# Residual of output groups two to four: a copy on ScalarE and a sum on Pool instead of one sum on VectorE

### What does this kernel compute?

```python
x = x + attention(ctx, layernorm(x), mask, ...)      # 64 x 64 tokens, 128 wide, 8 heads
# feed-forward, with every operand rounded to FP4 in blocks of 16
xn = layernorm(x)
gate, y = fp4_linear(xn, w_gate), fp4_linear(xn, w_up)   # 128 -> 352
h = silu(gate) * y
x = x + fp4_linear(h, w_down)                            # 352 -> 128
```

### What was edited?

VectorE keeps the residual of groups zero and one. For groups two to four ScalarE copies the bank to the staging buffer ahead of its SiLU of step 20, 24 and 28, and Pool adds x at the end of its steps u = 10, 12 and 14. TensorE's first down matmul of groups three to seven now waits for as many copies as come before it.

```diff
-D_BY_ACT = (NG - 3, NG - 2)
+D_BY_ACT = range(2, NG - 1)
...
                 if u == UNITS + 1:
                     hq_first_tile()
-                    residual_sum(D_BY_ACT[0])
-                    residual_sum(D_BY_ACT[1])
+                    residual_sum(NG - 3)
+                    residual_sum(NG - 2)
...
                     xq_of(NG - 1)
+                if u % 2 == 0 and D_BY_ACT[0] <= u // 2 - 3 < NG - 3:
+                    residual_sum(u // 2 - 3)
...
-                if m >= NT and (m - LAG - 1) % TILES == 0 and (m - LAG - 1) // TILES - 1 in D_BY_ACT:
+                if (m - LAG - 1) % TILES == 0 and (m - LAG - 1) // TILES - 1 in D_BY_ACT:
                     down_evac((m - LAG - 1) // TILES - 1)
...
                     elif g - 1 in D_BY_ACT:
-                        pe.wait_ge(d_ok, 1)
+                        pe.wait_ge(d_ok, D_BY_ACT.index(g - 1) + 1)
```

### What did one profiled run look like?

One profiled execution on the slowest core, in us unless ns is written; L12 is line 12 of the kernel. 1 busy time (PEld: TensorE's weight loads), 2 busy tenths in 40 slices (PEclk: granted clock), 3 DMA queues, 4 the chain that ended last, 5 costly groups with the idle time before them and its releaser, 6 DMA issues.

```text
span 198.0 us, 5829 instructions
## 1 busy us (share of the span) xinstructions
PE 183.7 (93%) x2097; PEld 141.4 (71%) x2097; DVE 178.1 (90%) x391; ACT 131.9 (67%) x280; POOL 142.9 (72%) x209
## 2 busy tenths in 40 slices
PE   5989998999989999999997999689999998999884
PEld 5665775869739778597685876367777776778784
DVE  6559899999979999979979998999999989999981
ACT  3075998959777789698876945475566482665661
POOL 6360884578998795873928487797999975876791
PEclk9999999999999999999999999999999999999999
DMA  5899970400200000000000000000101010101005
GB/s 196 256 263 352 370 228 7 157 7 22 87 3 2 3 3 0 5 0 3 5 0 3 5 0 0 0 0 7 53 0 53 3 53 0 53 3 56 0 2 162
DMA packets 13699, 12.00 MB, mean 61 GB/s; under 512 B 790, under 2 KB 10590, under 8 KB 13670
## 3 DMA queue, kind: packets, MB, share of 16 engines
q1 hardware_dynamic: 13086, 11.23, 17.9%
q10 hardware_dynamic: 584, 0.39, 0.6%
HBM read 9.52 MB, written 2.10 MB: 59 GB/s over the span
## 4 chain that ended last, share of the span: by engine, by line
PE 47%; POOL 22%; DVE 14%; issue 12%; ACT 2%; POOLq 0%; DVEq 0%; ACTq 0%
PE bank L1055 6%; PE bank L1146 5%; POOL wq_y L395 5%; PE bank L1043 5%; POOL hq L410 3%; POOL xn L284 3%; PE bank L1114 3%; PE bank L1111 3%; PE bank L1126 3%; DVE den L735 3%; PE bank L1049 2%; PE a_pair L1006 2%; PE bank L1152 2%; PE bank L1018 2%; PE bank L992 2%
## 5 line engine op out<-in xcount | busy, mean ns | idle before, releaser
L1146 PE MATMUL bank<-wdT,hT 128*128 128x128 f32 x186 | 26.4, 278 | 1.7 <-issue 0.8
L1111 PE MATMUL bank<-guT,xqT 128*128 128x352 f32 x64 | 24.5, 464 | 1.8 <-DVE hh L865 1.8
L1146 PEld LDWEIGHTS bank<-wdT,hT 128*128 128x128 f32 x186 | 23.2, 191 | 3.1 <-issue 1.9
L1114 PE MATMUL bank<-guT,xqT 128*128 128x352 f32 x64 | 24.2, 459 | 0.0
L410 POOL TENSOR_TENSOR hq<-wq_u,sch 128x704 f32<-128x704 f32 x15 | 21.2, 1413 | 3.6 <-DVE wq_u L891 3.5
L395 POOL TENSOR_TENSOR wq_y<-hh,ivh 128x704 f32<-128x704 f32 x15 | 21.1, 1407 | 3.0 <-ACT ivh L630 2.3
L735 DVE TENSOR_REDUCE den<-prob 128x8 f32<-128x512 f32 x32 | 19.8, 664 | 0.0
L1055 PE MATMUL bank<-wsT,cT 128*128 128x128 f32 x128 | 17.0, 277 | 1.6 <-DVE q_m L709 1.6
L624 ACT COPY hT<-bank 128x384 f32<-128x384 f32 x32 | 15.2, 474 | 5.1 <-PE bank L1126 5.1
L1126 PEld LDWEIGHTS bank<-ident,hq 128*128 128x128 f32 x96 | 12.0, 141 | 7.4 <-issue 2.9
L1126 PE MATMUL bank<-ident,hq 128*128 128x128 f32 x96 | 15.9, 274 | 1.5 <-POOL hq L410 0.9
(11 more groups left out here) (138 smaller groups left out, 507.3 us busy)
## 6 DMA issues: line engine op xcount, KB each, us to landing
cT<-in_ctxT SPq DMA_DIRECT2D x8, 512.0 KB, 5.2
x_all<-in_x SPq DMA_DIRECT2D x8, 256.0 KB, 6.7
mask_bc<-in_mask_rows SPq DMA_DIRECT2D x8, 256.0 KB, 6.5
out_y<-mask_bc SPq DMA_DIRECT2D x7, 256.0 KB, 2.2
wsT<-in_WsT ACTq DMA_DIRECT2D x1, 256.0 KB, 4.9
out_y<-mask_bc SPq DMA_DIRECT2D x1, 192.0 KB, 2.0
w_all<-in_wg SPq DMA_DIRECT2D x1, 176.0 KB
w_all<-in_wu SPq DMA_DIRECT2D x1, 176.0 KB
```

What stands on the lines that cost most here:

```text
L1111: nc.tensor.matmul(gu_bank[2 * n % 3][:, 0:I], xqT[g % 2][:, t], guT[:, 0, :], start=True, stop=True).then_inc(pe_g, 1)
L1114: nc.tensor.matmul(gu_bank[(2 * n + 1) % 3][:, 0:I], xqT[g % 2][:, t], guT[:, 1, :], start=True, stop=True).then_inc(pe_u, 1)
L1146: last = nc.tensor.matmul(bank[:, j * P:(j + 1) * P], hT[n % 2][:, c, :], wdT[:, c, :], start=(c == 0), stop=(c == 2))
```

### How long did it take before?

| what | us |
|---|---|
| median of 3 runs | 200.22 |
| the profiled execution, its own time | 199.75 |
| its span in the profile | 198.0 |
| busy: TensorE matmul / VectorE | 183.7 / 178.1 |
| busy: Pool / ScalarE | 142.9 / 131.9 |
| from 157 to 167 us, of 10: TensorE / VectorE / Pool / ScalarE | 8.86 / 9.37 / 6.25 / 5.98 |
| from 167 to 186 us, of 19: TensorE / VectorE / Pool / ScalarE | 18.92 / 18.34 / 14.97 / 11.84 |
| from 186 us to the end, of 12: TensorE / VectorE / Pool / ScalarE | 8.16 / 7.02 / 7.42 / 5.50 |
| granted TensorE clock, whole span | 1.00 |

### Did it help?

Run time went up by 0.56%.

| | before | after |
|---|---|---|
| median, 17 runs each | 200.22 us | 201.47 us |
| ratio of the times, 95% interval | | 1.0056 (1.0042 to 1.0070) |
| the profiled execution, its own time | 199.75 us | 201.64 us |
| its span in the profile | 198.0 us | 198.9 us |
| busy: VectorE / ScalarE / Pool | 178.1 / 131.9 / 142.9 us | 177.2 / 133.7 / 146.7 us |

The kernel became 0.56% slower, which is 1.1 us (0.8 to 1.4 us) of 200.22 us.

What follows compares the result with a forecast made beforehand. TensorE was taken to bound the tile pipeline from about 167 to 186 us, ScalarE and VectorE just before. The terms 0.6 + 0.4 + 0.5 = 1.5 us, less a little slack, gave 201.5 us, range 200.2 to 202.6 us.

Steps and rivals of the forecast that it cites:

- Group two, plus 0.6 us: Near 159 us on ScalarE: the copy stands between absolute value and the SiLU VectorE waits for, plus 0.6 us.
- Group three, plus 0.4 us: At the down matmul of 169.27 us: ScalarE's copy, queued behind its absolute value, ends near 169.6 us, plus 0.4 us.
- Group four, no wait of TensorE: In the stretch TensorE limits: the copy should end before TensorE needs the bank, nothing won.
- Pool's sum near the end, plus 0.5 us: Before Pool's product at 185.32 us: group four's 1.39 us sum, partly absorbed by idle time, adds about 0.5 us.
- slack elsewhere: Place in the kernel not named: it would eat a little of the summed 1.5 us.
- The way to the other side, 199.3 us: From 157 to 167 us VectorE is the limit: 0.68 us off it pulls the pipeline forward, copies fit ScalarE's idle time.

### Why was the prediction right in time and wrong in one of its steps?

The prediction gave 201.5 us (200.2 to 202.6), and the kernel takes 201.47 us. The main cause of the loss is what it named: ScalarE's instructions stand in every trace in the order of the program, and of the three new copies of 0.59 us, group two's stands in front of a SiLU that VectorE waits for, and group three's ends after TensorE is ready for the bank. With two of the copies moved to earlier places of the same engine, and all else of the change kept, the stretch from the down matmul of tile 11 to that of tile 27 took 35.11 us, against 36.00 us with the change and 35.07 us before it. With the sums on Pool left out and the copies kept it took 35.94 us.

- **Group two, plus 0.6 us: right, 0.52 us.** The forecast was that the copy stands between an absolute value and the SiLU for which VectorE waits, and it does: the SiLU started 0.55 us later. With this group alone changed, the loss in its stretch was 0.53 us. VectorE's idle time before the SiLU's result grew from 0.46 to 1.45 us, as said.
- **Group three, plus 0.4 us: right, 0.34 us.** The forecast was that the down matmul waits for a copy that ends later than VectorE's sum did, and it does. With this group alone changed it was 0.33 us. The copy could start only at 169.50 us, behind an absolute value, and TensorE was idle for 0.42 us.
- **Group four, no wait of TensorE: right.** From tile 16 to tile 24 both kernels take 17.74 us. TensorE won nothing there, as said, but VectorE did, and the forecast did not carry that into the next step.
- **Pool's sum near the end, plus 0.5 us: wrong, 0.07 us.** This is the step that failed. The forecast took the sum of group four, which stands on Pool in front of a product of the end, for 1.39 us and subtracted Pool's idle times of before (0.43 and 0.36 us), as though Pool would come to it at the old moment. But the 0.69 us taken off VectorE at 177 us let VectorE run ahead, and Pool's product in front of the sum started at 183.99 us where 183.50 + 0.91 = 184.41 us would have kept its distance: 0.42 us earlier. The sum was also shorter: 1.28 us, and it moved the next product by 1.20 us, from the end of the one at 183.99 us (185.38 us) to 186.58 us. So that product came 1.20 - 0.43 - 0.42 = 0.35 us late, and 0.28 of the 0.36 us of idle time behind it took up all but 0.07 us. The head start comes from group four: with only group two or only group three changed, the same product of Pool kept its distance (184.10 and 183.94 us, which is 183.50 us plus the 0.60 and 0.44 us by which TensorE was late), and with only group four changed it came 0.46 us early (183.83 against 183.50 + 0.79 us). With a sum of the same size put back on VectorE at that place, and all else of the change kept, the end took 0.52 us more (3.88 to 4.40 us), about 0.1 us of it because that sum was longer than the old one. So the forecast's 0.5 us is about what Pool's sum costs when VectorE isn't relieved. The forecast knew both facts, and priced the one as if the other didn't hold.
- **The sum.** The terms measured in the trace are 0.52 + 0.34 + 0.07 = 0.93 us, not the forecast's 1.5, of which it kept 1.3 and left 0.2 to slack elsewhere; the times say 1.1 us (0.8 to 1.4). Part of the agreement in time is thus luck. The terms were 0.57 us too large together, 0.43 us of it in Pool's sum; the 0.2 us left to slack hid a part of that. The rest is hidden because the medians lie 1.25 us apart and not 0.93 us; the interval of the ratio holds 0.93 us, and what makes this difference was not looked for.
- **The way to the other side, 199.3 us,** asked that VectorE's work be the limit from 157 to 167 us and the copies fit into ScalarE's idle time. With group two's copy in ScalarE's idle time and VectorE relieved of 0.68 us as in the change, the stretch from tile 11 to 15 took 11.03 us against 10.98 us before: nothing was pulled forward, so VectorE's work was not the limit.

What stays open: with group four alone changed the ratio was 0.9972 (0.9950 to 0.9994), though its trace takes 0.07 us more from tile 11 to tile 27 than that of the kernel before. The shortest spans of the two are equal (198.0 us), and why the kernel before had more long runs beside it isn't known. Which of the two waits of group two, that of VectorE for the SiLU or that of TensorE for the bank (1.67 us), would alone have cost how much wasn't tried; the chain of waits goes through the SiLU.

### What carries over to other kernels?

Before work is moved to the less busy engine, find the instruction in front of which it lands there, and who waits for that: ScalarE was idle a third of the time, and a copy of 0.59 us still cost 0.5 us in one place and nothing 2 us earlier. An engine's idle time is worth most where it already waits for something else. When one change both relieves an engine and loads another that it feeds, work out when the second gets its input under the change, and don't subtract idle times read from the kernel before.

### What did the runs show of the hardware?

Sums and products of VectorE and Pool disturbed each other only in some pairs. The clearest pair is Pool's product at 178 us in the kernel with the change and a sum put back on VectorE. Pool's product of 704 elements took 1.39 us beside VectorE's sum with one input in PSUM (before the change, VectorE from 168.49 to 169.17 us):

```profile
168.75 1.39 POOL L410 TENSOR_TENSOR hq<-wq_u,sch 128x704 f32<-128x704 f32 x1
```

Beside the sum with both inputs in SBUF, at 178 us, it took 1.83 us and the sum 0.79 us; the row of Pool in the run with the sum put back is

```profile
178.32 1.83 POOL L410 TENSOR_TENSOR hq<-wq_u,sch 128x704 f32<-128x704 f32 x1
```

The Trainium skill, "SBUF — State Buffer", section "SBUF: two separate sides", says that the port pair shared by the two is held for a whole instruction when VectorE has two inputs in SBUF and GpSimd's reads SBUF. The row agrees in kind, not fully in size: Pool's product took 1.83 - 1.39 = 0.44 us longer, while VectorE's sum still ran for 0.59 us (178.91 - 178.32).

VectorE can be the one that is held up. Its last product of the kernel before, with both inputs in SBUF, started while Pool's sums ran (from 191.09 us):

```profile
191.27 1.47 DVE L927 TENSOR_TENSOR hq<-wq_u,sch 128x352 f32<-128x352 f32 x1
```

VectorE's products of 352 elements with one input in PSUM took 0.50 us in the mean of 32. What this product takes with Pool idle, no run shows.
